# A mixture-of-experts block: a first gathered chunk of two tiles, and the routing steps in another order

**Trace summary.** The page is one execution under the profiler, slowest core; times in us unless marked ns, Lnnn a source line. Parts: engine busy times, 40 slices in busy tenths (PEclk is TensorE's granted clock), DMA queues, the critical chain, the costliest instruction groups (busy, mean ns, idle before and its releaser), DMA issues.

```text
span 147.2 us, 3069 instructions
## 1 busy us (share of the span) xinstructions
PE 123.8 (84%) x1274; PEld 104.2 (71%) x1274; DVE 49.1 (33%) x148; ACT 46.2 (31%) x128; POOL 16.2 (11%) x24
## 2 busy tenths in 40 slices
PE   5999998989978669999999999999999999940000
PEld 5532365869977459889999899999999999830000
DVE  2000357761589991027000043000020000242563
ACT  3000017431596144230344413234414442500100
POOL 5000000350000000000000000000000000037782
PEclk9999999999999999999999999999999999997555
DMA  4999700000790029890799998991000010002322
GB/s 142 357 400 410 282 4 4 4 0 4 261 377 10 0 50 301 301 303 14 274 367 384 412 412 269 313 342 37 17 27 0 27 31 27 27 27 80 80 80 80
DMA packets 10189, 24.06 MB, mean 163 GB/s; under 512 B 2104, under 2 KB 5184, under 8 KB 10176
## 3 DMA queue, kind: packets, MB, share of 16 engines
q1 hardware_dynamic: 9648, 22.94, 42.9%
q0 software_dynamic: 384, 0.79, 2.0%
q10 hardware_dynamic: 144, 0.14, 0.4%
HBM read 22.00 MB, written 1.87 MB: 162 GB/s over the span
## 4 chain that ended last, share of the span: by engine, by line
PE 73%; DVE 10%; POOL 5%; ACT 4%; issue 4%; DMA 3%; POOLq 0%; DVEq 0%
PE banks L1015 21%; PE banks L1000 13%; PE banks L1005 8%; PE banks L985 7%; PE banks L796 5%; POOL y_back L375 5%; PE banks L837 4%; DVE pick L648 3%; PE banks L872 3%; PE banks L789 2%; PE banks L801 2%; DMA y_back<-y_slots,slot_at 2%; PE banks L857 1%; PE banks L911 1%; ACT x L437 1%
## 5 line engine op out<-in xcount | busy, mean ns | idle before, releaser
L1015 PE MATMUL banks<-w_sb,hidden 128*128 128x192 f32 x180 | 32.7, 332 | 0.0
L1015 PEld LDWEIGHTS banks<-w_sb,hidden 128*128 128x128 f32 x180 | 29.1, 190 | 1.5
L1000 PE MATMUL banks<-xg_a,w_sb 128*128 128x128 f32 x180 | 22.7, 276 | 2.5 <-DVE slot_at L719 1.3
L1000 PEld LDWEIGHTS banks<-xg_a,w_sb 128*128 128x128 f32 x180 | 21.9, 192 | 3.1 <-issue 1.6
L459 ACT ACTIVATE hidden<-banks,cols 128x128 f32<-128x128 f32 x48 | 13.2, 375 | 23.2 <-PE banks L1005 23.2
L742 DVE COPY y_tile<-banks 128x192 f32<-128x192 f32 x15 | 5.4, 357 | 45.1 <-PE banks L1015 45.1
L375 POOL DMA_INDIRECT y_back<-y_slots,slot_at x8 | 7.8, 974 | 101.4 <-DMA y_slots<-y_tile 99.3
L459 ACT ACTIVATE hidden<-banks,b_extra 128x128 f32<-128x128 f32 x42 | 11.6, 375 | 20.0 <-PE banks L1005 20.0
L1005 PE MATMUL banks<-xg_b,w_sb 64*128 64x128 f32 x180 | 14.1, 289 | 0.0
L1005 PEld LDWEIGHTS banks<-xg_b,w_sb 64*128 64x128 f32 x180 | 11.2, 187 | 1.8
L985 PE MATMUL banks<-pick,xs_hi 128*128 128x512 f32 (+1 forms) x32 | 10.0, 393 | 0.4 <-DVE pick L648 0.4
(11 more groups left out here) (140 smaller groups left out, 117.3 us busy)
## 6 DMA issues: line engine op xcount, KB each, us to landing
w_sb<-in_w_dram SPq DMA_DIRECT2D x30, 576.0 KB, 6.0
xw_sb<-in_xw_dram SPq DMA_DIRECT2D x6, 352.0 KB, 5.1
y_slots<-y_tile SPq DMA_DIRECT2D x15, 96.0 KB, 3.1
wqk<-in_wqk_dram SPq DMA_DIRECT2D x1, 384.0 KB, 6.9
wv<-in_wv_dram SPq DMA_DIRECT2D x1, 384.0 KB, 7.4
out_dram<-y_out SPq DMA_DIRECT2D x4, 96.0 KB, 1.6
woutd<-in_woutd_dram SPq DMA_DIRECT2D x1, 193.0 KB, 6.9
wout<-in_wout_dram SPq DMA_DIRECT2D x1, 192.0 KB, 7.4
```

The source lines that it names most:

```text
L1000: pe.matmul(up_part(j, t), w1_sb[s][:, P * t:P * (t + 1)], xa[:, at], start=(t < 2), stop=False, skip_group_check=True)
L1015: mm = pe.matmul(down_part(j), hidden[j % 2][:, t, :], w2_sb[s][:, t, :], start=(t == 0), stop=(t == HT - 1))
```

**Starting point.**

| | before |
|---|---|
| time, median of 3 runs | 148.16 us (147.46 to 148.77) |
| profiled execution: its own time | 148.98 us |
| profiled execution: its span | 147.2 us |
| TensorE matmul (PE) busy | 123.8 us, 84% |
| TensorE weight load (PEld) busy | 104.2 us, 71% |
| VectorE (DVE) busy | 49.1 us, 33% |
| ScalarE (ACT) busy | 46.2 us, 31% |

**Task.**

```python
h = _layernorm(h + attention(h))                 # x1 in the kernel
logits = h @ Wr + br                             # 512 tokens, 8 experts
gates = softmax(logits); top_g, top_i = top_k(gates, 2)
for e in range(8):
    w_e = sum(top_g * (top_i == e), axis=-1)
    y = gelu(h @ W1[e] + b1[e]) @ W2[e] + b2[e]  # 192 -> 768 -> 192
    out = out + w_e[:, None] * y
return _layernorm(h + out)
```

**Modification.**

- The chunks become 2, 4, 2, 4 and 3 tiles (`CHUNKS`, `CHUNK_OF`).
- The counts are signalled twice: once when the ranks are there, once when the totals by expert are there, which move to a bank of their own.
- VectorE makes the first comparisons right behind the ranks; the rests of x1 (`xs_lo`) and the logits' shift come behind them. Within a gather all `xs_hi` matmuls come before the `xs_lo` ones.
- Copy of the first chunk and the second comparisons come before the routing of the extra tiles; the second gather comes right behind the first `up`.
- TensorE no longer waits for the slot numbers; it waits for the numbers of the extra tiles' experts before the first `down`.
- SyncE loads the extra tiles' weights before it stores a tile's result, and waits for a later `up` with it.

```diff
-    CHUNKS = [range(c, min(c + CHUNK, TILES)) for c in range(0, TILES, CHUNK)]
+    CHUNKS = [range(0, 2), range(2, 6), range(6, 8), range(8, 12), range(12, 15)]
+    CHUNK_OF = [c for c, tiles in enumerate(CHUNKS) for _ in tiles]
...
-        total = bank[7][:, NT * EXPERTS:(NT + 1) * EXPERTS]
+        total = bank[6][:, 0:EXPERTS]
...
+            for k in range(EXTRA):
+                e = sp.value_load(whose_no[0:1, k:k + 1], min_val=0, max_val=EXPERTS - 1)
+                sp.wait_ge(down_done, k + 1)
+                sp.wait_ge(up_done, HT * (k + 5))
+                load(k, w1[bass.ds(e, 1)]..., w2[bass.ds(e, 1)]...)
...
+                store(k)
+            for j in range(EXTRA, TILES):
+                store(j)
...
@@ VectorE @@
-            lshift = logit - best                  (shift_ready)
-            dve.wait_ge(xs_hi_ready, 2)
-            xs_lo = x1 - xs_hi                     (xs_lo_ready, two instructions)
             dve.wait_ge(counted, 1)
             rank1 = (rank + 1) * chosen
             pick_rows(0)
+            dve.wait_ge(xs_hi_ready, 2)
+            xs_lo = x1 - xs_hi                     (xs_lo_ready, two instructions)
+            lshift = logit - best                  (shift_ready)
+            copy_tail(0)
+            pick_rows(1)
+            dve.wait_ge(counted, 2)
             fuller, over, ..., whose_no, ..., over_row
-            copy_tail(0)
-            pick_rows(1)
             own_at, own, slot, ..., slot_at        (slots_ready)
             lsum, ..., gate                        (gate_ready)
+            copy_tail(1)
+            pick_rows(2)
@@ TensorE @@
                 for w in range(1, NT):
-                    pe.matmul(counts[:, EXPERTS * w:], ...)
+                    mm = pe.matmul(counts[:, EXPERTS * w:], ...)
+                mm.then_inc(counted, 1)
                 for w in range(NT):
-                    mm = pe.matmul(total, ..., start=False, ...)
+                    mm = pe.matmul(total, ..., start=(w == 0), ...)
                 mm.then_inc(counted, 1)
-            warm(WARM_COPY, bank[6])
+            warm(WARM_COPY, bank[5])
...
-                for w in range(NT):
-                    pe.wait_ge(pick_ready, NT * c + w + 1)
-                    for xs in (xs_hi, xs_lo):
+                for xs in (xs_hi, xs_lo):
+                    for w in range(NT):
+                        if xs is xs_hi:
+                            pe.wait_ge(pick_ready, NT * c + w + 1)
+                        elif c == 0:
+                            pe.wait_ge(xs_lo_ready, 2)
...
             pe.wait_ge(xs_hi_ready, 2)
-            pe.wait_ge(xs_lo_ready, 2)
             gather(0)
             pe.wait_ge(x1_act, NT)
-            pe.wait_ge(rt, 1)
+            pe.wait_ge(logits_out, 1)
             up(0)
-            pe.wait_ge(slots_ready, 1)
+            gather(1)
             for j in range(TILES):
                 if j + 1 < TILES:
                     up(j + 1)
-                if j % CHUNK == 1 and j + 3 < TILES:
-                    gather(j // CHUNK + 1)
+                if j + 3 < TILES and CHUNK_OF[j + 3] > CHUNK_OF[j + 2]:
+                    gather(CHUNK_OF[j + 3])
+                if j == 0:
+                    pe.wait_ge(whose_ready, 1)
                 down(j)
```

More of the change, by code:

```diff
@@ L298, in _, with load @@
             sp.dma_start(wout[:, :, 0:E], wout_in).then_inc(wout_here, 16)
[L299 to L304, removed]
+            def load(s, w1_e, w2_e):
+                sp.dma_start(w1_sb[s][:, :], w1_e).then_inc(w1_in[s], 16)
+                sp.dma_start(w2_sb[s][:, :, :], w2_e).then_inc(w2_in[s], 16)
+            load(0, w1[0], w2[0])
@@ L305, in _, with store @@
+            load(1, w1[1], w2[1])
             sp.dma_start(b2_sb[:, :], b2).then_inc(b2_here, 16)
             sp.wait_ge(attn_b_done, 1)
-            load(2)
-            load(3)
+            load(2, w1[2], w2[2])
+            load(3, w1[3], w2[3])
             for e in range(4, EXPERTS):
                 sp.wait_ge(up_done, HT * (e - 3))
-                load(e)
-            sp.wait_ge(whose_ready, 1)
-            for j in range(TILES):
+                load(e, w1[e], w2[e])
+            def store(j):
@@ L317, in _ @@
                 sp.wait_ge(y_tile_ready, j + 1)
                 sp.dma_start(y_slots[P * j:P * (j + 1), :], y_tile[:, j, :]).then_inc(y_stored, 16)
[L319 to L328, removed]
+            sp.wait_ge(whose_ready, 1)
@@ new lines, in _ @@
+            for k in range(EXTRA):
+                e = sp.value_load(whose_no[0:1, k:k + 1], min_val=0, max_val=EXPERTS - 1)
+                sp.wait_ge(down_done, k + 1)
+                sp.wait_ge(up_done, HT * (k + 5))
+                load(k, w1[bass.ds(e, 1)].rearrange("o p f -> (o p) f"),
+                     w2[bass.ds(e, 1)].rearrange("o p t f -> (o p) t f"))
+                sp.dma_start(b1_extra[:, k, :], b1[bass.ds(e, 1)].rearrange("o p t -> (o p) t")) \
+                    .then_inc(b1_in[k], 16)
+                store(k)
@@ L464, in _ @@
                 gelu(j)
-                if j % CHUNK == 2 and j + 2 < TILES:
-                    copy_main(j // CHUNK + 1)
+                if j + 2 < TILES and CHUNK_OF[j + 2] > CHUNK_OF[j + 1]:
+                    copy_main(CHUNK_OF[j + 2])
             for wp in range(NT):
@@ L477, in _ @@
             nc.vector.memset(extra_sum[:, 0:1], 0.0).then_inc(zeros_ready, 1)
+            dve.wait_ge(cols_here, 16)
             dve.wait_ge(all_ones, 1)
@@ L644, in pick_rows @@
                 n = len(CHUNKS[c])
+                first = CHUNKS[c][0]
                 for w in range(NT):
-                    rows = rank1[:, w, CHUNK * c:CHUNK * c + n] if c < 2 else \
-                        over_row[:, w, CHUNK * (c - 2):CHUNK * (c - 2) + n]
+                    rows = rank1[:, w, first:first + n] if first < EXPERTS else \
+                        over_row[:, w, first - EXPERTS:first - EXPERTS + n]
                     nc.vector.tensor_tensor(
@@ L662, in _ @@
             pick_rows(0)
+            dve.wait_ge(xs_hi_ready, 2)
+            nc.vector.tensor_tensor(xs_lo[:, :, 0:E], x1[:, :, :], xs_hi[:, :, 0:E].bitcast(F32),
+                                    ALU.subtract).then_inc(xs_lo_ready, 1)
+            nc.vector.tensor_tensor(xs_lo[:, :, E:2 * P], x1[:, :, EA:E],
+                                    xs_hi[:, :, E:2 * P].bitcast(F32),
+                                    ALU.subtract).then_inc(xs_lo_ready, 1)
+            nc.vector.tensor_tensor(
+                lshift[:, :, :], logit[:, :, 0:EXPERTS + TOP_K],
+                logit[:, :, EXPERTS:EXPERTS + 1].broadcast_to([P, NT, EXPERTS + TOP_K]),
+                ALU.subtract).then_inc(shift_ready, 1)
+            copy_tail(0)
+            pick_rows(1)
+            dve.wait_ge(counted, 2)
             rt_step(nc.vector.tensor_tensor(
@@ L670, in _ @@
                 out=over[:, :, :], in0=rank, scalar=float(P), in1=chosen[:, :, :].bitcast(F32),
-                op0=ALU.is_ge, op1=ALU.mult))
+                op0=ALU.is_ge, op1=ALU.mult), wait=False)
+            rt_step(nc.vector.tensor_tensor(
+                own_at[:, :, :], rank,
+                cols[:, C_E128:C_E128 + EXPERTS].unsqueeze(1).broadcast_to([P, NT, EXPERTS]),
+                ALU.add))
             rt_step(nc.vector.tensor_reduce(extra[:, :], fuller[:, :, :], AX, ALU.add))
@@ L733, in _ @@
                                     ALU.add).then_inc(gate_ready, 1)
+            copy_tail(1)
+            pick_rows(2)
             for j in range(TILES):
-                if j % CHUNK == 1 and j + 3 < TILES:
-                    c = j // CHUNK + 1
+                if j + 3 < TILES and CHUNK_OF[j + 3] > CHUNK_OF[j + 2]:
+                    c = CHUNK_OF[j + 3]
                     copy_tail(c)
@@ L965, in count_rows @@
                 for w in range(1, NT):
-                    pe.matmul(counts[:, EXPERTS * w:], ones_r[:, :], of(0, NT - w), start=False,
+                    mm = pe.matmul(counts[:, EXPERTS * w:], ones_r[:, :], of(0, NT - w), start=False,
                               stop=False, skip_group_check=True)
+                mm.then_inc(counted, 1)
                 for w in range(NT):
-                    mm = pe.matmul(total, ones_r[:, :], of(w, w + 1), start=False,
+                    mm = pe.matmul(total, ones_r[:, :], of(w, w + 1), start=(w == 0),
                                    stop=(w == NT - 1), skip_group_check=True)
@@ L992, in up @@
                 s = j if j < EXPERTS else j - EXPERTS
-                at = slice(P * (j % CHUNK), P * (j % CHUNK + 1))
+                c = CHUNK_OF[j]
+                at = slice(P * (j - CHUNKS[c][0]), P * (j - CHUNKS[c][0] + 1))
                 pe.wait_ge(w1_in[s], 16 if j < EXPERTS else 32)
-                pe.wait_ge(xg_ready, 2 * (j // CHUNK + 1))
+                pe.wait_ge(xg_ready, 2 * (c + 1))
                 if j > 1:
                     pe.wait_ge(gelu_done, HT * (j - 1))
```

(2 more changed lines are left out.)

**Predicted.** TensorE's gapless run from about 57 to 128 us was taken as the bound; -1.75 (earlier first up) - 1.4 (filled wait) - 0.25 (slow start) + 1.85 (extra gather) = -1.55 us, so 146.6 us, range 145.8 to 147.6.

**Outcome.** The edit saved 1.1% of the run time.

| | before | after |
|---|---|---|
| time, median | 148.57 us (147.46 to 148.89, 7 runs) | 146.86 us (145.97 to 147.60, 7 runs) |
| ratio after to before | | 0.989, 95% interval 0.9845 to 0.9935 |
| profiled execution: its time, its span | 148.98 us, 147.2 us | 145.97 us, 144.2 us |

What follows compares the result with a forecast made beforehand.

Steps and rivals of the forecast that it cites:

- TensorE runs solid behind this stretch, so only its start and its work count: From about 57 to 128 us TensorE runs gapless; the change acts only through that stretch's start and its matmul work.
- First up 1.75 us earlier, released by ScalarE: First expert's up matmuls start near 49.15 instead of 50.90 us, after ScalarE's Gelu table load to 48.7 and a copy.
- the Exp table loads ahead of the wait for the shift: On ScalarE before the first up: the Exp table itself loads ahead of the wait, outside the 1.75 us from the exponential.
- The old wait filled, and the second up without a slow start: 1.4 and 0.25 us: Between first two ups: four-tile gather fills TensorE's idle wait, saving 1.4 us, plus 0.25 us of second up's slow start.
- One gather of two tiles more: 1.85 us: Added TensorE work: one more two-tile gather, about 1.85 us, judged by 3.93 us for four tiles and 2.99 for three.
- The clock may halve for the four-tile gather, after the new idle stretches: Strongest way to slower: TensorE idles twice before first up; a halved clock would add 3.9 us, about 150.5 us.

**Why the prediction was right.**

The main cause of the measured 1.1% is that TensorE no longer stands still for 1.34 us between the first two experts' up matmuls, waiting for the slot numbers. With that one wait moved behind the second up and nothing else changed, the kernel took 0.9914 of the time before (interval 0.9882 to 0.9947; the whole change: 0.989, interval 0.9845 to 0.9935), and the last down ended 83.73 us after the start of the record that writes `chosen` (VectorE's last step ahead of the reordered ones), just where the whole change ends it, against 85.13 before. The lowest times agree: 147.38 us before (20 runs), 145.98 with the wait alone moved, 145.97 with the whole change.

Forecast were 146.6 us and -1.55 us; the traces give -1.40 us from `chosen` to the last down, and the runs a ratio worth about 1.6 us. That the median, 146.86 us, comes so close is partly luck: the stretch ahead of `chosen` differed by up to 1.57 us between profiled executions (42.99 before, 41.42 with the wait alone moved), and the kernel before gave a median of 148.57 us in 7 runs and 147.69 in 13 others. Whether the gain is more or less than 1% the interval leaves open. Term by term:

- *TensorE runs solid behind this stretch, so only its start and its work count.* Held. From the second up on the chain is matmuls without a gap until the last down, and from there to the end of the span it is 19.1 us before (147.2 - 128.12) and 19.0 after (144.2 - 125.23).
- *First up 1.75 us earlier, released by ScalarE.* Measured 1.79 (7.91 to 6.12 after `chosen`). The mechanism was right too: the gather ended at 46.57 and VectorE's copy at 47.02, but ScalarE was busy with the exponential, the Gelu table (1.28 us) and a dummy operation until 47.21, because the logits' shift that feeds the exponential now comes behind the rests of x1. That the Exp table loads ahead of the wait for the shift, which the rows that the forecast names for it do not show, held: it loaded from 41.99, and the exponential started at 45.46. With the shift alone put back the first up came 0.45 us earlier. The Trainium skill, "ScalarE: Activation LUTs", section "What ACT_TABLE_LOAD costs", gives about 1283 ns for such a load, and a drain of about 1380 ns with it. The trace agrees on the load, 1.28 us; no such drain shows here, the load starts 0.01 us behind the exponential (45.46 + 0.24 = 45.70, then 45.71), and the next operation 0.02 us behind the load (45.71 + 1.28 = 46.99, then 47.01).
- *The old wait filled, and the second up without a slow start: 1.4 and 0.25 us.* Measured together 1.61: from the first up to the first down, the gather left out, 6.26 us before (50.90 to 57.16) and 4.65 after (56.19 - 47.62 - 3.92).
- *One gather of two tiles more: 1.85 us.* The gathers behind the first up sum to 12.85 us after (3.92 + 2.03 + 3.93 + 2.97) and 10.84 before (3.92 + 3.93 + 2.99), so 2.01 us. This is the term that was too small, by 0.16 us, and makes up the difference between -1.55 and -1.40. The rows it was taken from give more: three tiles take 2.99 us, the fourth adds 0.94, and 2.99 less 0.94 is 2.05.
- *The clock may halve for the four-tile gather, after the new idle stretches.* It did not: the granted clock was 1.00, the level of 2.4 GHz, from 41.50 to 55.32 us, the gather from 50.06 to 53.98 in it.

What the sum hid is that two of its terms belong together. The two-tile chunk starts the first up 1.84 us earlier and puts one gather more behind it. That gather takes 2.03 us, but the down right behind a gather takes 1.95 us of the chain and not 2.15, so it costs 1.83 on balance. (The kernels before and after both have three such downs, so the sum above has the gather in full.) With chunks of four and all else as changed, the last down ended at the same 83.73 us. Shift and rests behind the comparisons are no gain but a loss: with both back ahead of them the last down came 0.58 us earlier. VectorE stands idle there for 0.76 us in the kernel after, waiting for the counts, and in the old order the rests stood in that wait. By the traces 0.39 of the 0.58 us come from the shift and 0.19 from the rests. The Trainium skill, "Perfetto Trace Analysis", section "Optimization Strategy", tells to take the gaps on the engine one optimizes for and to find the semaphore that ends each. The trace agrees here: the one gap of 1.34 us ahead of the second up, ended by the slot numbers, is nearly all of the 1.40 us gained.

In the kernel after it is the four-tile gather that covers the wait: the slot numbers were written by 53.64 us (12.14 after `chosen`, against 11.65 before), and the gather ended at 53.98. A kernel with the new chunks and order, but with TensorE still waiting for the slot numbers right behind the first up, was not run.

Left open as well: the loading order of the extra tiles' weights was not run by itself. In the chain of the kernel after no piece behind the first up waits for a load, and the kernel with only the wait moved, with the old order, ended its last down at the same place.

**What to carry to other kernels.**

A wait on the busiest engine that stands ahead of independent work can be worth its whole length (here 1.34 us of wait, 1.40 gained), and one moved line can be the entire gain of a change of many; look for it before reordering what feeds that engine. Splitting off a smaller first chunk only pays if what it saves ahead of the start is more than what it puts back behind it (here 1.84 us against 1.83, so nothing). When a step is put off, see who else it feeds: the shift took 0.12 us of VectorE's part of the chain, and put off it held the first up back by 0.45 us by way of ScalarE's table load.

**What the hardware showed beyond what was expected.**

- The same four embedding matmuls, the first after the warm-up ones, took between 1.88 and 3.39 us in the six profiled executions at a granted clock of 1.00 (its upper level, 2.4 GHz) throughout. In the slowest of them (the kernel before) the last two of the four weight loads took 0.34 us each, in the changed kernel 0.19. The difference, 1.5 us, is about as large as the spread of one kernel's times here (145.97 to 147.60 us after), and it is why profiles were compared from a common record.
- A first up after TensorE's pause took 1.58 us for its 12 main matmul records at a granted clock of 1.00; the next up right behind it still took 1.53 of the chain in the kernel with only the wait moved, while with a four-tile gather in between, as in the changed kernel, it took the 1.34 of the steady run. The two-tile gathers show the same: the eight `xs_lo` matmuls behind a pause of 0.56 us took 1.20 us, 0.150 each, against 0.127 in the steady run. What makes them slow was not tried.
